# A graph-attention kernel: four TensorE waits split by block, and five loads moved in the DMA queue

**Trace summary.** One profiled execution on the slowest core, in us unless ns is written; L12 is line 12 of the kernel. 1 busy time (PEld: TensorE's weight loads), 2 busy tenths in 40 slices (PEclk: granted clock), 3 DMA queues, 4 the chain that ended last, 5 costly groups with the idle time before them and its releaser, 6 DMA issues.

```text
span 1851.5 us, 26219 instructions
## 1 busy us (share of the span) xinstructions
PE 1800.7 (97%) x8331; PEld 821.5 (44%) x8331; DVE 1453.9 (79%) x2461; ACT 1048.2 (57%) x1600; POOL 790.9 (43%) x648
## 2 busy tenths in 40 slices
PE   4889999999999999999999999999999999999999
PEld 1334444444444444444444444444444444444444
DVE  7999988887877878887787878878887787877342
ACT  5887665646556555565646556556565656646231
POOL 2255254543525444353543525444253543536141
PEclk9989999999999999999999999999999999999999
DMA  6987934656355463654556365462654546354301
GB/s 208 221 190 176 237 95 122 146 121 174 82 149 146 117 171 78 160 141 110 153 120 165 93 148 140 113 180 69 161 147 109 156 110 161 106 148 120 75 23 46
DMA packets 379635, 249.33 MB, mean 135 GB/s; under 512 B 313040, under 2 KB 313040, under 8 KB 379472
## 3 DMA queue, kind: packets, MB, share of 16 engines
q1 hardware_dynamic: 379472, 247.27, 52.5%
HBM read 138.15 MB, written 33.55 MB: 93 GB/s over the span
## 4 chain that ended last, share of the span: by engine, by line
PE 86%; DVE 3%; SPq 1%; DMA 1%; ACT 1%; issue 1%; POOL 0%; POOLq 0%; DVEq 0%; ACTq 0%
PE sums L1063 63%; PE sums L1069 11%; PE sums L1077 11%; DMA PT<-rows_lo 1%; SPq L625 1%; PE s_rows L1033 1%; DVE rows_lo L962 0%; DVE elu L940 0%; DVE probs L983 0%; POOL h_lo L695 0%; DVE stats_of L994 0%; DVE probs L989 0%; DVE yT_lo L951 0%; DVE gT_hi L983 0%; DVE stats_of L1015 0%
## 5 line engine op out<-in xcount | busy, mean ns | idle before, releaser
L1063 PE MATMUL sums<-PT,h_hi 128*128 128x512 f16 x1792 | 533.0, 379 | 1.7 <-DMA PT<-rows_lo 1.7
L1063 PE MATMUL sums<-PT,h_lo 128*128 128x512 f16 x896 | 339.6, 379 | 0.0
L707 POOL TENSOR_TENSOR h_lo<-h,h_hi 128x512 f16<-128x512 f32 x128 | 165.6, 1294 | 399.0 <-ACT h_hi L816 399.0
L688 POOL TENSOR_TENSOR x<-x,elu 128x512 f32<-128x512 f32 x124 | 165.8, 1341 | 362.0 <-DVE elu L942 189.6
L1063 PEld LDWEIGHTS sums<-PT,h_hi 128*128 128x128 f16 x1792 | 174.9, 98 | 214.0 <-DVE elu L942 2.1
L1069 PE MATMUL sums<-adjT_hi,h_hi 128*128 128x512 f16 x1024 | 244.1, 380 | 3.6 <-DVE h_lo L932 3.4
L1077 PE MATMUL sums<-adjT_hi,h_lo 128*128 128x512 f16 x1024 | 244.1, 380 | 0.0
L695 POOL TENSOR_TENSOR h_lo<-h,h_hi 128x512 f16<-128x512 f32 x128 | 169.1, 1324 | 117.2 <-ACT h_hi L801 116.9
L1063 PE MATMUL sums<-w_hi,yT_hi 128*128 128x512 f16 x512 | 194.0, 379 | 0.0
L1063 PE MATMUL sums<-w_lo,yT_hi 128*128 128x512 f16 x512 | 194.0, 379 | 0.0
L1063 PE MATMUL sums<-w_hi,yT_lo 128*128 128x512 f16 x512 | 194.0, 379 | 0.0
(11 more groups left out here) (131 smaller groups left out, 2867.8 us busy)
## 6 DMA issues: line engine op xcount, KB each, us to landing
adj_in<-in_adj_dram SPq DMA_DIRECT2D x128, 512.0 KB, 3.9
x<-in_x_dram SPq DMA_DIRECT2D x124, 256.0 KB, 3.2
out_dram<-x SPq DMA_DIRECT2D x124, 256.0 KB, 2.6
x_in<-in_x_dram SPq DMA_DIRECT2D x120, 256.0 KB, 3.3
h_hi<-in_adj_dram SPq DMA_DIRECT2D x4, 512.0 KB, 5.0
PT<-rows_hi SPq DMA_TRANSPOSE x128, 3.5
PT<-rows_lo SPq DMA_TRANSPOSE x128, 3.3
h_lo<-in_adj_dram SPq DMA_DIRECT2D x4, 512.0 KB, 5.0
```

The costliest lines, as they stand in the source:

```text
L688: pool.tensor_tensor(x1_of(b, n), x1_of(b, n), elu[:, n % 2, :], ALU.add).then_inc(x1_ready, 1)
L707: pool.tensor_tensor(h0_lo[:, b.parity, n, :], h0_of(b, n), h0_hi[:, b.parity, n, :], ALU.subtract)\
L1063: last = pe.matmul(bank, stationary, moving, start=(j == 0), stop=(j == len(pairs) - 1))
```

**Old kernel.**

| what | value |
|---|---|
| time, median of 3 runs | 1853.46 us (1853.31 to 1853.56) |
| time of the profiled execution | 1853.33 us |
| its span in the trace | 1851.5 us |
| TensorE busy | 1800.7 us, 97% |
| VectorE busy | 1453.9 us, 79%; 9 tenths in each of the four slices from 46 to 231 us, 7 or 8 later |
| granted TensorE clock | 0.994 |
| chain of waits, share of TensorE | 86% |
| last 96 matmuls in that chain | 20.73 us, 0.216 us each |

**Task.**

```python
h = jnp.maximum(_layernorm(x), 0.0)                 # layer 0: graph attention
h = jnp.einsum('bnc,cf->bnf', h, W)
e = leaky_relu(s1[:, :, None] + s2[:, None, :], 0.2) * mask   # s1 = h.a1, s2 = h.a2
att = jax.nn.softmax(e, axis=2)
x = x + jax.nn.elu(att @ h + beta * h)
h = jnp.maximum(_layernorm(x), 0.0)                 # layer 1: adjacency product
x = x + (adj @ h) @ weight + bias
```

**Patch.** The order of the tables is steady, batch 0, 1, 2, 3. Loads of batch 3's `x` tiles 1 to 3 and of batch 2's `adj` tiles 4 and 5 move behind slot 2211, the transposes of batch 2's fourth softmax tile; two of batch 3's statistics follow. TensorE's wait ahead of batch 0's first `gw`, of batch 0's and batch 15's `y` and of batch 15's `gw` becomes one for each block that the next matmuls read, and the first half of batch 0's `y` waits for the first four adjacency transposes only. Within the groups of `y` that wait so, the high and the low matmul of a block follow each other.

```diff
@@ -57,12 +57,12 @@
                [0, 4, 20, 41, 50, 58, 62, 66],
                [70, 75, 180, 313, 545, 634, 716, 771],
                [1119, 1175, 1230, 1259, 1395, 1489, 1571, 1575],
-               [1834, 1946, 1989, 2036, 2471, 2493, 2647, 2713])
+               [1834, 2216, 2217, 2218, 2471, 2493, 2647, 2713])
 STATS0 = Times([27, 38, 45, 57, 118, 209, 311, 334],
                [29, 45, 61, 85, 100, 149, 228, 237],
                [273, 314, 323, 384, 784, 909, 917, 926],
                [1236, 1252, 1316, 1334, 1461, 1532, 1643, 1669],
-               [2221, 2254, 2299, 2376, 2553, 2596, 2741, 2750])
+               [2221, 2300, 2340, 2378, 2553, 2596, 2741, 2750])
 RSTD0 = Times([140, 419],
               [102, 262],
               [413, 949],
@@ -103,7 +103,7 @@
 LOAD_ADJ = Times([360, 587, 588, 624, 714, 1081, 1143, 1327],
                  [309, 317, 439, 469, 540, 593, 638, 672],
                  [732, 1264, 1318, 1399, 1419, 1567, 1657, 1712],
-                 [1838, 1951, 2010, 2028, 2126, 2137, 2475, 2497],
+                 [1838, 1951, 2010, 2028, 2214, 2215, 2475, 2497],
                  [2823, 2897, 3030, 3102, 3273, 3369],
                  at_end=([], [1, 2]))
 SCORES = Times([640, 693, 756, 829, 855, 947, 1149, 1363],
@@ -764,6 +764,10 @@
                         .then_inc(elu_exp_ready, 1)
                 for n in tiles_at(YT_HI.of(b), time):
                     half, d = divmod(n, K)
+                    if b.first and n == 0:
+
+                        for turned in adj_hi_turned:
+                            act.wait_ge(turned, 32)
                     act.wait_ge(y_done, b.count(T, n + 1))
                     act.activation(yT_hi[:, d, half * HALF:(half + 1) * HALF], sums[d][:, :], ACT.Copy,
                                    scale=Y_SCALE / (TOP * H_SCALE)).then_inc(yT_hi_ready, 1)
@@ -1033,7 +1037,7 @@
                 return pe.transpose(into[:, k * P:(k + 1) * P], column.to_broadcast([P, P]), ident[:, :])
 
             pe.wait_ge(consts_ready, 3)
-            low = []
+            inexact_adj = []
 
             blocks = [block for _, *block in sorted(
                 (SLOTS * number + times.of(Batch(0, number))[TH * half], kind, number, half)
@@ -1042,13 +1046,14 @@
 
             def adj_low():
 
-                if low:
+                if inexact_adj:
                     return
                 pe.wait_ge(w_split, 2)
+
                 for turned in adj_hi_turned:
-                    pe.wait_ge(turned, 32)
+                    pe.wait_ge(turned, 16)
                 pe.wait_ge(inexact_ready, 1)
-                low.append(pe.value_load(inexact[0:1, 0:1], min_val=0, max_val=1))
+                inexact_adj.append(pe.value_load(inexact[0:1, 0:1], min_val=0, max_val=1))
 
             def bank_free(kind, b, half, i):
 
@@ -1058,24 +1063,42 @@
                     kind_, at_, half_ = blocks[before]
                     at_least(pe, emptied[kind_], Batch(b.pair, b.offset + at_ - at).count(T, TH * half_ + i + 1))
 
-            def products(bank, pairs):
+            def products(bank, pairs, part=None):
+
                 for j, (stationary, moving) in enumerate(pairs):
+                    if part and j % 3 == 0:
+                        part(j // 3)
                     last = pe.matmul(bank, stationary, moving, start=(j == 0), stop=(j == len(pairs) - 1))
                 return last
 
-            def y_terms(d, half, tiles, start=False, stop=False, low_turned=()):
+            def y_terms(d, half, tiles, start=False, stop=False, low_turned=(), ready=None):
                 cols, rows = slice(d * P, (d + 1) * P), slice(half * HALF, (half + 1) * HALF)
-                for j in tiles:
+
+                def high(j):
                     pe.matmul(sums[d][:, :], h1_hi[:, j, cols], adjT_hi[:, j, rows], start=(start and j == tiles[0]), stop=False)
+
+                def low(j, stop=False):
+                    return pe.matmul(sums[d][:, :], h1_lo[:, j, cols], adjT_hi[:, j, rows], start=False, stop=stop)
+
+                together = tiles
+                if ready:
+
+                    for j in tiles[:-1]:
+                        ready(j)
+                        high(j)
+                        low(j)
+                    together = tiles[-1:]
+                    ready(tiles[-1])
+                for j in together:
+                    high(j)
                 if stop:
-                    with pe.If(low[0] > 0):
+                    with pe.If(inexact_adj[0] > 0):
                         for turned in low_turned:
                             pe.wait_ge(turned, 32)
                         for j in range(T):
                             pe.matmul(sums[d][:, :], h1_hi[:, j, cols], adjT_lo[:, j, rows], start=False, stop=False)
-                for j in tiles:
-                    last = pe.matmul(sums[d][:, :], h1_lo[:, j, cols], adjT_hi[:, j, rows], start=False,
-                                     stop=(stop and j == tiles[-1]))
+                for j in together:
+                    last = low(j, stop=(stop and j == tiles[-1]))
                 return last
 
             def group(b, time):
@@ -1109,39 +1132,56 @@
                     bank_free("gw", b, n // TH, n % TH)
                     if b.weights_first:
                         mine = slice(n * P, (n + 1) * P)
-                        pe.wait_ge(gT_lo_ready, b.count(T, T))
                         pe.wait_ge(rows_turned[n], b.count(32, 32))
+                        if b.first and n == 0:
+                            def part(j):
+                                pe.wait_ge(gT_lo_ready, j + 1)
+                        else:
+                            part = None
+                            pe.wait_ge(gT_lo_ready, b.count(T, T))
                         products(sums[n % 4][:, :], [
                             pair for j in range(T) for pair in (
                                 (PT_hi[:, j, mine], h0_hi[:, b.parity, j, :]),
                                 (PT_hi[:, j, mine], h0_lo[:, b.parity, j, :]),
                                 (PT_lo[:, j, mine], h0_hi[:, b.parity, j, :]))
-                        ]).then_inc(gw_done, 1)
+                        ], part).then_inc(gw_done, 1)
                         continue
-                    pe.wait_ge(gT_lo_ready, b.count(T, TH * (n // TH + 1)))
+                    if b.last and n % TH == 0:
+                        def part(c):
+                            pe.wait_ge(gT_lo_ready, b.count(T, n + c + 1))
+                    else:
+                        part = None
+                        pe.wait_ge(gT_lo_ready, b.count(T, TH * (n // TH + 1)))
                     products(sums[n % 4][:, :], [
                         pair for c in range(K) for pair in (
                             (gT_hi[:, c, rows], w_hi[:, c, :]),
                             (gT_hi[:, c, rows], w_lo[:, c, :]),
                             (gT_lo[:, c, rows], w_hi[:, c, :]))
-                    ]).then_inc(gw_done, 1)
+                    ], part).then_inc(gw_done, 1)
                 for n in tiles_at(Y.of(b), time):
                     half, d = divmod(n, K)
                     if b.first and n == 0:
                         adj_low()
+                    if b.first and n == TH:
+                        for turned in adj_hi_turned:
+                            pe.wait_ge(turned, 32)
                     early = (b.first or b.last) and half == 0
+
+                    def ready(j):
+                        pe.wait_ge(h1_lo_ready, b.count(T, j + 1))
+
                     if early and n == 0:
 
-                        pe.wait_ge(h1_lo_ready, b.count(T, TH))
                         for d_early in range(K):
                             bank_free("y", b, half, d_early)
-                            y_terms(d_early, half, range(TH), start=True)
+                            y_terms(d_early, half, range(TH), start=True, ready=None if d_early else ready)
                     if not early:
                         bank_free("y", b, half, d)
-                    if n == 0:
-                        pe.wait_ge(h1_lo_ready, b.count(T, T))
+                        if n == 0:
+                            pe.wait_ge(h1_lo_ready, b.count(T, T))
                     y_terms(d, half, range(TH, T) if early else range(T), start=not early, stop=True,
-                            low_turned=adj_lo_turned if b.first and n == 0 else ()).then_inc(y_done, 1)
+                            low_turned=adj_lo_turned if b.first and n == 0 else (),
+                            ready=ready if early and n == 0 else None).then_inc(y_done, 1)
                 for n in tiles_at(OUT.of(b), time):
                     rows = slice(n * P, (n + 1) * P)
                     bank_free("out", b, n // TH, n % TH)
```

**Estimate beforehand.** TensorE, busy for 97% of the span, was taken to bound the kernel. Gains of 3.3 us at the start and 1.6 us at the end sum to 4.9 us, giving 1848.6 us, range 1845.6 to 1851.4.

**Effect.** About level: a run takes 0.16% less time than it did.

The changed kernel took 1850.9 us (median of 22 runs, 1848.85 to 1853.7); beside it the kernel before took 1854.03 us (22 runs, 1851.92 to 1855.55). The ratio is 0.9984, with an interval of [0.9979, 0.999]: 0.16% or about 3 us faster (3.0 by the ratio, 3.1 between the medians). Single runs of either kernel are spread over 4 to 5 us, so one trace against one trace shows where time went, but its total is known only to a microsecond or two.

The account below looks back on a forecast made before the run.

Parts of the forecast that it names:

- Nothing to gain at batch 0's first attention product: Batch 0's first attention product: its 3.21 us wait can go, but a later TensorE wait for VectorE's ELU grows equally; counted 0.
- 2.2 us at batch 0's adjacency product: Batch 0's first adjacency product: the 3.38 us wait goes, a new 1.2 us wait for the last block comes; 2.2 us left.
- 3.3 us at the start in all: Up to batch 2's first attention product: its 1.66 us transpose wait shrinks as transposes land 2 to 5 us earlier; 3.3 us total.
- 1.6 us at the end: Last 75 us: the 1.65 us wait goes, the next of 0.25 us at least partly; 1.3 to 1.9, say 1.6 us.
- The strongest way to the other side: Later loads delay batch 2's rows 4 to 7 or batch 3's normalisation; TensorE waits 6 us more, 1855 us; slower 0.04.

**Why the prediction was right on the whole, and too high by two fifths.**

The prediction said 1848.6 us, in a range of 1845.6 to 1851.4; the kernel took 1850.9 us beside 1854.03 us before, so 3.0 us were gained of the 4.9 that were counted. It held faster for likeliest (0.6) and did not say from what size a change counts as faster: the kernel is faster beyond the noise ([0.9979, 0.999]), by under 0.2%.

The main cause of the measured outcome is the waits that were split, at two places that add up, and not the loads. With the splits at batch 15 alone the kernel took 1852.62 us beside 1854.66 (ratio 0.9989, 2.0 us faster), with the splits at batch 0's adjacency product alone 1851.76 beside 1853.57 (ratio 0.9988, 2.2 us faster), with the moved loads and statistics alone 1854.65 beside 1854.66. All splits without the moves took 1849.03 us beside 1854.66 (ratio 0.9975, [0.9964, 0.9986]), which is no less of a gain than that of the whole change (0.9984, [0.9979, 0.999]); the intervals overlap, so the times do not show that the moves cost anything.

- *Nothing to gain at batch 0's first attention product, because VectorE's ELU takes it back 50 us later.* Right in what it comes to, wrong in where. TensorE started there 1.9 us earlier (2.2 us of the 3.2 us wait stayed), and with the half clock behind the old wait gone it was soon 3.6 us ahead. All but 0.1 us of that was lost within 23 us: at the fourth product of that group TensorE now waits 1.78 us for batch 0's softmax transposes, and at the fifth 2.17 us for the ELU, where it had been 0.61. The later wait for the ELU, which should have grown by the gain, stayed at 2.2 us (2.26 before).
- *2.2 us at batch 0's adjacency product: 3.4 us of wait go, 1.2 us come back at the last low half.* The size came out (2.15 us), but partly by luck, for terms were missing. TensorE brought 0.5 us along; with the wait of 3.38 us gone it was 4.0 us ahead at its first matmul there, and 5.7 us ahead behind the stretch where the kernel before ran at half the clock (3.4 us at 0.50), 1.7 us that the prediction had not counted. The last low half took 2.1 us back (a wait of 1.85 us) where 1.2 were counted, and a PSUM bank that VectorE empties another 0.95 (a wait of 0.78 us) where nothing was. Behind the product it was 2.65 us ahead, 2.15 more than it had brought. What was not counted on either side, 1.7 us gained and 1.85 us lost, nearly cancels.
- *3.3 us at the start in all, because five loads fewer bring batch 2's transposes 2 to 5 us forward.* This is the step that failed, twice. The transposes did land evenly (3.1 to 3.5 us after their issue, where it had been up to 8.5), and the wait of 1.66 us went, so that TensorE was 4.39 us ahead there. Moved alone the loads brought the last of these transposes 2.5 us forward in the one trace there is, as was forecast, and the kernel gained nothing. But they were not needed for most of it: in the trace with the splits and the old loads batch 2's attention product still came 3.6 us earlier, as batch 2's third softmax row did by 2.1 us. That the softmax comes along because it shares VectorE with batch 1's ELU, and the ELU follows TensorE, is the reading of it; with the splits at batch 0's adjacency product alone, in one trace, the product came only 1.25 us earlier, so which split pulls it stays open. And the lead was not kept: 21 us later batch 1's adjacency product waits for all eight low halves of batch 1's second normalisation, which had been ready only 1.2 us before they were needed (258.15 and 259.31 us); there 1.89 us came back as a new wait. With that wait split as well the kernel took 1848.85 us, ratio 0.9971. The trace after was 2.32 us ahead behind it, where 3.3 had been counted.
- *1.6 us at the end.* Right, and a little low: 2.23 us in every trace with these splits, since the second wait (0.25 us) went in full as well as the first.
- *The strongest way to the other side, later loads that hold up batches 2 and 3.* No such wait of 6 us came. In a small form it is likely there: the chain to batch 1's last low half was 1.1 to 1.3 us longer in each of the three traces with the loads and statistics moved. Moving the statistics alone lengthened it by 0.4 us, so that the cause is not settled.

Start and end of the trace after add up to 2.32 + 2.23 = 4.55 us, and the runs show 3.0 [1.9 to 3.9]. In the traces the rest is found: the steady stretch took 1.56 us longer after the change, with two waits of 0.77 and 0.78 us inside adjacency products, of which the trace before has none. The six other kernels have one or two such waits each, with the same code there, also the one whose start is unchanged; what makes them, and whether the kernel before has them in other executions, is not known.

**What to carry to other kernels.**

A wait that is taken off the critical engine is worth its length only up to the next place where that engine waits for a chain that it does not drive: look up, at each later wait and at each dependency that was only just met, by how much it was met. A gain behind which nothing follows (here the last batch, 2.2 us) is kept whole, one at the start is eaten piece by piece. And before transfers are moved to make data come earlier, look at what makes the data: where its maker itself waits for the engine that was freed, the data can come along by itself (3.6 us here, with the old loads).

**What the runs showed of the hardware.**

A wait of TensorE can cost more than its length. After idle times of 3.38 us (before) and 2.04 us (batch 0's adjacency splits alone) the granted clock was 0.50 for the next 3.4 us, and each time 1.7 us more were lost in which TensorE counts as busy. In all three traces that keep the wait ahead of batch 0's adjacency product the clock fell there, in none of the five without it. The length of a wait does not tell it alone: in the trace after the clock fell behind a wait of 2.17 us (84.82 us; 0.50 from 85.7 to 89.1) and stayed at 1.00 behind waits of 2.19 us (59.60 us), 2.20 us (115.00 us), 1.85 us (149.64 us) and 1.89 us (256.02 us). The waits view does not show this loss; the windows view does.

TensorE's wait of 3.38 us also outlasted what it was thought to wait for. By the trace the last of the adjacency transposes landed at 142.77 us and the first matmul started at 144.42 us, 1.65 us later; in the two other traces with that wait it was 1.7 us too (142.89 and 144.59 us with batch 15's splits alone, 143.32 and 145.02 us with the loads and statistics alone). Between the two stands a load of a flag into a register of TensorE's queue. With the earlier wait it was done while products were still running, and no idle time is left; that the flag's load took these 1.7 us was not tried by itself.
